# DLRM interaction and tower on one core: two lookups of the next unit moved between the gram steps, layer 3 and two transposed groups moved ahead of the third lookup

## The chip, the cores and the metric

One core of a Trainium2 chip runs the whole kernel. The metric is the device time of one execution in microseconds (us), lower is better. A number of repeated executions gives a median and a spread; one further execution is profiled, and all rows below come from that one.

## The reference

For 2048 samples there is a dense vector of 128 floats and 26 embedding vectors of 128 floats, each picked by an index from a table of its own (1,000 to 125,000 rows). The 27 vectors of a sample are multiplied pairwise, the 351 distinct products are put behind the dense vector, and a three-layer tower follows.

```python
combined = jnp.concatenate([dense[:, None, :], embeddings], axis=1)     # 2048 x 27 x 128
interactions = jnp.einsum('bfd,bgd->bfg', combined, combined)
iu, ju = jnp.triu_indices(27, k=1)
z = jnp.concatenate([dense, interactions[:, iu, ju]], axis=1)           # 128 + 351
h = jnp.concatenate([z, dense], axis=1)                                 # 607
h = jnp.maximum(h @ W_top1 + b_top1, 0.0)                               # 512
h = jnp.maximum(h @ W_top2 + b_top2, 0.0)                               # 256
y = h @ W_top3                                                          # 1
```

## The kernel before

The 2048 samples are eight **units** (u = 0 to 7) of 256 samples, each of two **tiles** (t = 0, 1) of 128. A unit needs 26 embedding vectors per sample in a transposed layout `embT` (128 features on the partitions), and gets them in two ways.

- Sixteen tables are **gathered**. GpSimd issues one indirect DMA per table and tile (L337), 32 per unit and 256 in all, into `emb[t]`. They stand in groups of four vectors, four groups per tile. TensorE turns a group by four transposes into a bank of `tp` (`turn(u, t, g)`, L685), and ScalarE copies it into `embT` (`turned(u, t, g)`, L480).
- Ten small tables of 1000 rows are **looked up** by matmul. VectorE makes a one-hot array `hot` from the float indices in eight instructions (`make_hot(v, k)`, L378), TensorE multiplies it by the high and low part of the table in 16 matmuls into a bank of `op` (`look_up(v, k)`, L667), ScalarE copies the bank out (`looked_up(v, k)`, L480). There are two `hot` buffers and two `op` banks, used in turn. The indices come by DMA in five chunks per unit (L214), two tables each, and ScalarE turns a chunk into floats (`to_float(v, c)`, L491).

Then TensorE computes the **grams** of a unit in four steps of 128 small matmuls (`grams(u, t, b)`, L696), and ScalarE copies each out (`gram_out`, L480). SyncE writes the grams of the unit to DRAM (`write_gram`, L253 and L254) and reads them back in 15 transfers with the pair products on the partitions (`read_pairs`, L183). ScalarE and VectorE split them in a high and a low part (`cut_pairs`, L537 by way of L480, and L430). The tower of unit u-1 runs within the gram steps of unit u: `layer_1` in two halves and `layer_2` (L676), `layer_3` (L778), with `hidden_1`, `hidden_2`, `result` on ScalarE and `cut_h` on VectorE.

Every engine runs an order written out by hand; the engines meet only at semaphores. The body of one unit from 1 to 6 on TensorE is: `grams(u,0,0)`, `turn(u,1,2)`, `layer_1(u-1,0)`, `grams(u,0,1)`, `turn(u,1,3)`, `layer_1(u-1,1)`, `grams(u,1,0)`, `layer_2(u-1)`, `grams(u,1,1)`, then the ten lookups of unit u+1 with six `turn`s of unit u+1 after lookups 1, 2, 4, 5, 7, 9, and `layer_3(u-1)`. Unit 0 has no tower yet and already makes lookups 0 and 1 of unit 1 between its gram steps. Unit 7 has no lookups after it. It ends in a tail that writes and reads its own grams and runs its tower.

These waits matter below. `turn` waits for the gathered group in `emb`. `grams(u, t, 0)` waits until ScalarE has copied all that it reads from `op` and from the groups of its tile:

```python
if b == 0:
    wait_of_parity(pe, tp_free, number(u, t, NG - 1))
    wait_of_parity(pe, op_free, (u + 1) * NX - 1)
```

`look_up(v, k)` waits for `hot` and for the copy of lookup k-2 (`op_free`). `make_hot(v, k)` waits for lookup k-2 (`op_full`) and for the floats of its chunk (`idx_float`). ScalarE copies lookups 0 and 1 of the next unit only after the last gram copy `gram_out(u,1,1)`, since `embT` is a single buffer.

Of the kernel before, what the change touches and what calls it, by code (L numbers as in the profile page):

```python
# [10 lines left out]
def dlrm_tower_kernel(nc, dense, ids, ids_hot, tables, tables_hot, w_top1, b_top1, w_top2, b_top2, w_top3, scratch, out):  # L11
# [10 lines left out]
    NX = len(tables_hot)  # L22
# [36 lines left out]
    with ctx:  # L59
# [134 lines left out]
        def last_gram(t):  # L194

            return flat(gram[:, :, :])[:, t * F * Q:(t + 1) * F * Q].rearrange("p (f q) -> p f q", q=Q)

        T_AFTER = {1: (0, 0), 2: (0, 1), 4: (0, 2), 5: (0, 3), 7: (1, 0), 9: (1, 1)}
        FLOAT_AFTER = {1: 2, 3: 3, 5: 4}
        FLOAT_OF_1 = {2: 3, 5: 4}  # L200
# [277 lines left out]
        def _(act):  # L478
# [3 lines left out]
            def to_float(v, c):  # L482
                if v == U:
                    return
                ids_of = idx_hot[c][0:VP, :]
                if v == 0:
                    act.wait_ge(s_spread, c + 1)
                    nc.scalar.activation(ids_of, spread[c][0:VP, :], ACT.Identity, bias=less_row[0:VP, :]).then_inc(idx_float, 1)
                    return
                act.wait_ge(s_idx_hot[c], 16 * (v + 1))  # L490
                nc.scalar.activation(ids_of, ids_of.bitcast(i32), ACT.Identity, bias=less_row[0:VP, :]).then_inc(idx_float, 1)  # L491
# [20 lines left out]
            def turned(u, t, g):  # L512
                vectors = GROUPS[g]
                n = number(u, t, g)
                of_b = embT[:, t, 0:P * F].rearrange("p (b f) -> p f b", f=F)
                if g == 0:
                    act.wait_ge(s_dense, 16 * (u + 1))
                    copy(of_b[:, 0, :].rearrange("p (j q) -> p j q", q=Q), denseT[:, :, t * Q:(t + 1) * Q])
                act.wait_ge(tp_full[n % 2], n // 2 + 1)
                copy(of_b[:, 1 + vectors[0]:2 + vectors[-1], :],  # L520
                     tp[n % 2][:, 0:len(vectors) * P].rearrange("p (f b) -> p f b", b=P)).then_inc(tp_free[n % 2], 1)
# [49 lines left out]
            def result(u):  # L571
                act.wait_ge(l3_full, u + 1)
                copy(y[:, u * TILES:(u + 1) * TILES], wp[1][:, 0:TILES]).then_inc(y_done, 1)
# [8 lines left out]
            for k in range(NX + 2):  # L582
# [4 lines left out]
                if k >= 2:  # L587
                    looked_up(0, k - 2)
                    if k - 2 in T_AFTER:
                        turned(0, *T_AFTER[k - 2])  # L590
            to_float(1, 0)
            act.wait_ge(s_small, 32)
            for u in range(U):
                if u + 1 == U:
                    gram_out(u, 0, 0)
                    turned(u, 1, 2)
                    hidden_1(u - 1, 0)
                    gram_out(u, 0, 1)
                    turned(u, 1, 3)
                    hidden_1(u - 1, 1)  # L600
                    gram_out(u, 1, 0)
                    hidden_2(u - 1)
                    gram_out(u, 1, 1)
                    result(u - 1)
                    cut_tile_0()
                    act.wait_ge(s_scratch, (U + 1) * 32)
                    for read in READS[1::2]:
                        read_last(act, read, 1, s_pairs_tile_1[read[3]])
                    for c in range(ZC):
                        cut_tile_1(c)  # L610
                    break
                gram_out(u, 0, 0)
                if u == 0:
                    cut_piece(0)
                    cut_piece(2)
                turned(u, 1, 2)
                if u:
                    hidden_1(u - 1, 0)
                else:
                    to_float(1, 1)  # L620
                gram_out(u, 0, 1)
                turned(u, 1, 3)
                if u:
                    hidden_1(u - 1, 1)
                else:
                    cut_piece(1)
                    to_float(1, 2)
                gram_out(u, 1, 0)
                if u:
                    hidden_2(u - 1)  # L630
                else:
                    cut_piece(3)
                    cut_piece(4)
                gram_out(u, 1, 1)
                if u:
                    to_float(u + 1, 1)
                floats = FLOAT_AFTER if u else FLOAT_OF_1
                for k in range(NX):
                    looked_up(u + 1, k)
                    if k in T_AFTER:  # L640
                        turned(u + 1, *T_AFTER[k])
                    if k in floats:
                        to_float(u + 1, floats[k])
                    elif k == NX - 3:
                        to_float(u + 2, 0)
                    if u == 0 and k == 1:
                        cut_piece(5)
                    if k == PAIRS_AFTER:
                        cut_pairs(u)
                if u:  # L650
                    result(u - 1)
            last_tower()
            act.wait_ge(y_done, U - 1 + TILES)
            act.dma_start(out, y[:, :]).then_inc(s_out, 16)
# [3 lines left out]
        def _(pe):  # L658
            def look_up(v, k):
                n = v * NX + k  # L660
                pe.wait_ge(hot_made, n + 1)
                wait(pe, op_free[n % 2], (n - 2) // 2 + 1)
                if v == 0:
                    pe.wait_ge(tab_lo_done, k + 1)
                for c in range(VC):
                    for part_of in (tab_hi, tab_lo):
                        last = nc.tensor.matmul(op[n % 2][:, 0:N], part_of[:, k, c, :], hot[n % 2][:, c, :],  # L667
                                                start=(c == 0 and part_of is tab_hi),
                                                stop=(c == VC - 1 and part_of is tab_lo))
                last.then_inc(op_full[n % 2], 1)  # L670
# [17 lines left out]
            def grams(u, t, b):  # L688
# [3 lines that stand above are left out]
                wait(pe, gp_free[b], u * TILES + t)  # L692
                for q in range(QB):
                    for j in range(J):
                        at = (j * Q + b * QB + q) * F
                        last = nc.tensor.matmul(gp[b][32 * j:32 * j + 32, q * F:(q + 1) * F],  # L696
                                                embT[:, t, at:at + 32], embT[:, t, at:at + F], start=True, stop=True)
                last.then_inc(gp_full[b], 1)
# [54 lines left out]
            def layer_1(u, a):  # L753
                if a == 0:
                    pe.wait_ge(w_lo_done, PIECES)
                    pe.wait_ge(dense_cut, u + 1)
                    pe.wait_ge(pairs_cut, u + 1)
                    wait(pe, h2_done, u * M2)
                else:
                    wait(pe, y_done, u)  # L760
                for i in range(2):
                    last = block_1(u, 2 * a + i)
                last.then_inc(l1_full, 1)
# [28 lines left out]
            for k in range(NX):  # L792
                look_up(0, k)
                if k in T_AFTER:
                    turn(0, *T_AFTER[k])
            for u in range(U):
                if u + 1 == U:
                    grams(u, 0, 0)
                    turn(u, 1, 2)
                    layer_1(u - 1, 0)  # L800
                    grams(u, 0, 1)
                    turn(u, 1, 3)
                    layer_1(u - 1, 1)
                    grams(u, 1, 0)
                    layer_2(u - 1)
                    grams(u, 1, 1)
                    layer_3(u - 1)
                    last_dense()
                    keep_busy()
                    break  # L810
                grams(u, 0, 0)
                if u:
                    turn(u, 1, 2)
                    layer_1(u - 1, 0)
                else:
                    look_up(1, 0)
                    turn(0, 1, 2)
                grams(u, 0, 1)
                turn(u, 1, 3)
                if u:  # L820
                    layer_1(u - 1, 1)
                grams(u, 1, 0)
                if u:
                    layer_2(u - 1)
                else:
                    look_up(1, 1)
                grams(u, 1, 1)
                for k in range(NX):
                    if u or k > 1:
                        look_up(u + 1, k)  # L830
                    if k in T_AFTER:
                        turn(u + 1, *T_AFTER[k])
                if u:
                    layer_3(u - 1)
            last_tower()


# [63 lines left out]
```

## Time and profile before

| | |
|---|---|
| median of 3 executions | 371.67 us (369.67 to 373.4) |
| the profiled execution | 369.34 us |
| its span, first to last instruction | 367.5 us |
| mean granted TensorE clock | 0.981 |
| TensorE matmul busy | 333.6 us (91%) |
| TensorE weight load busy | 317.2 us (86%) |
| GpSimd busy | 255.3 us (69%) |
| ScalarE busy | 213.3 us (58%) |
| VectorE busy | 192.0 us (52%) |

The profiled execution's time is 1.84 us more than its span, and 2.33 us less than the median. Engines in the rows are PE (TensorE matmul), PEld (its weight loads), DVE (VectorE), ACT (ScalarE), POOL (GpSimd) and SP (SyncE, whose DMA issues are SPq). Matmuls overlap in the pipeline, so the start of one to the start of the next tells more than a duration. Instructions that issue a DMA on SyncE aren't counted as busy.

### The profile page before, as it was taken

What the parts mean: (1) busy time and instruction counts of PE and PEld (TensorE: products, weight loads), DVE (VectorE), ACT (ScalarE), POOL (GpSimd) and SP (SyncE); (2) the same over time, 40 slices, a digit from 0 to 9 for tenths busy, and PEclk for the clock granted to TensorE, in tenths of its full rate; (3) what the DMA queues carried; (4) which work ended last, traced back from release to release, by engine and by line L of the source; (5) the groups of instructions that cost most, each with busy time, mean ns of one, the idle gap of its engine ahead of it and who ended that gap; (6) DMA issues with size and microseconds to landing.
All of it is one profiled execution on the core that took longest, in us unless ns stands there. A gap on an engine that the chain in (4) does not pass through costs nothing.

```text
span 367.5 us, 14538 instructions
## 1 busy us (share of the span) xinstructions
PE 333.6 (91%) x6331; PEld 317.2 (86%) x6331; DVE 192.0 (52%) x710; ACT 213.3 (58%) x304; POOL 255.3 (69%) x264
## 2 busy tenths in 40 slices
PE   3886767899999989998999999998999999998997
PEld 1876657898899979997999889997899889997996
DVE  5999453674168622873168523872178523850111
ACT  5696554675366734784476745774377644763422
POOL 6787777777777777777777777777777777773000
PEclk9999986999999999999999999999999999998999
DMA  7975752763256324552365325553265225411230
GB/s 219 250 183 161 217 158 53 265 174 93 75 202 150 109 73 148 153 165 82 74 211 161 102 64 184 136 152 84 68 214 157 84 61 191 108 50 40 90 99 1
DMA packets 34240, 48.36 MB, mean 132 GB/s; under 512 B 19770, under 2 KB 21690, under 8 KB 34177
## 3 DMA queue, kind: packets, MB, share of 16 engines
q1 hardware_dynamic: 25084, 30.53, 27.0%
q0 software_dynamic: 8192, 16.79, 18.1%
q8 instruction: 50, 0.82, 0.9%
q10 hardware_dynamic: 901, 0.11, 0.2%
q14 instruction: 13, 0.11, 0.1%
HBM read 36.91 MB, written 10.49 MB: 129 GB/s over the span
## 4 chain that ended last, share of the span: by engine, by line
PE 49%; POOL 31%; issue 12%; DMA 5%; DVE 2%; ACT 1%; POOLq 0%; SPq 0%
POOL emb L337 31%; PE op L667 20%; PE wp L676 12%; PE gp L696 8%; PE tp L685 4%; DMA emb<-in_tbl,idx 4%; PE gp L724 2%; DVE hot L378 1%; DMA more<-in_W_top 1%; DMA idx<-in_ids 1%; PE wp L778 0%; POOLq L59 0%; DVE w_lo L389 0%; PE op L709 0%; PE wp L748 0%
## 5 line engine op out<-in xcount | busy, mean ns | idle before, releaser
L337 POOL DMA_INDIRECT emb<-in_tbl,idx x256 | 254.4, 994 | 79.5 <-issue 76.5
L378 DVE TENSOR_SCALAR hot<-idx_hot 125x256 fp32r<-125x256 f32 x640 | 149.2, 305 | 68.1 <-PE op L667 56.4
L667 PE MATMUL op<-hot,tab_hi 125*128 125x256 f32 x640 | 164.9, 296 | 7.9 <-DVE hot L378 6.9
L667 PE MATMUL op<-hot,tab_lo 125*128 125x256 f32 x640 | 159.6, 287 | 0.0
L667 PEld LDWEIGHTS op<-hot,tab_hi 125*128 125x128 f32 x640 | 124.9, 195 | 10.4 <-DVE hot L378 8.5
L667 PEld LDWEIGHTS op<-hot,tab_lo 125*128 125x128 f32 x640 | 125.1, 196 | 0.0
L480 ACT ACTIVATE embT<-tp 128x512 f32<-128x512 f32 x64 | 82.6, 1291 | 8.8 <-PE tp L685 8.7
L480 ACT ACTIVATE embT<-op 128x256 f32<-128x256 f32 x80 | 55.8, 700 | 41.4 <-PE op L667 40.1
L696 PE MATMUL gp<-embT 128*32 128x27 f32 x4096 | 54.7, 196 | 8.5 <-issue 5.1
L696 PEld LDWEIGHTS gp<-embT 128*32 128x32 f32 x4096 | 45.8, 110 | 18.0 <-issue 13.1
L480 ACT ACTIVATE gram<-gp 128x432 f32<-128x432 f32 x32 | 30.1, 939 | 47.2 <-PE gp L696 47.2
L685 PE MATMUL tp<-ident,emb 128*128 128x128 f32 x256 | 39.7, 277 | 10.1 <-DMA emb<-in_tbl,idx 9.9
L400 DVE SCALAR_TENSOR_TENSOR h_lo<-wp,h_hi 128x512 fp32r<-128x512 f32 x14 | 9.7, 692 | 68.4 <-ACT h_hi L563 63.9
L685 PEld LDWEIGHTS tp<-ident,emb 128*128 128x128 f32 x256 | 28.9, 140 | 12.0 <-DMA emb<-in_tbl,idx 11.5
L491 ACT ACTIVATE idx_hot<-idx_hot,less_row 125x512 f32<-125x512 int32 x35 | 24.2, 691 | 0.0
L676 PE MATMUL wp<-pairs_hi,wz_hi 117*128 117x256 f32 (+1 forms) x84 | 24.1, 287 | 0.0
L676 PE MATMUL wp<-pairs_lo,wz_hi 117*128 117x256 f32 (+1 forms) x84 | 24.1, 287 | 0.0
L676 PE MATMUL wp<-pairs_hi,wz_lo 117*128 117x256 f32 (+1 forms) x84 | 24.1, 287 | 0.0
L563 ACT ACTIVATE h_hi<-wp 128x512 fp32r<-128x512 f32 x14 | 8.4, 598 | 20.3 <-PE wp L676 20.3
L676 PEld LDWEIGHTS wp<-pairs_lo,wz_hi 117*128 117x128 f32 (+1 forms) x84 | 16.6, 197 | 0.0
L676 PE MATMUL wp<-h_hi,w_hi 128*128 128x256 f32 x56 | 16.3, 291 | 0.2 <-DVE h_lo L400 0.2
L676 PEld LDWEIGHTS wp<-pairs_hi,wz_hi 117*128 117x128 f32 (+1 forms) x84 | 16.5, 196 | 0.0
(103 smaller groups left out, 269.8 us busy)
## 6 DMA issues: line engine op xcount, KB each, us to landing
idx_hot<-in_ids_hot SPq DMA_DIRECT2D x35, 256.0 KB
scratch<-gram SPq DMA_DIRECT2D x7, 864.0 KB
emb<-in_tbl,idx POOLq DMA_INDIRECT x256
scratch<-gram SPq DMA_DIRECT2D x7, 416.0 KB
spare<-scratch SPq DMA_DIRECT2D x77, 27.0 KB
emb<-in_tbl SPq DMA_DIRECT2D x4, 448.0 KB
gram<-in_tbl SPq DMA_DIRECT2D x3, 448.0 KB
spare<-in_tbl SPq DMA_DIRECT2D x3, 448.0 KB
```

Of the source, the lines that this page charges most:

```text
L337: nc.gpsimd.indirect_dma_start(emb[t][:, f, :], None, tables[f], bass.IndirectOffsetOnAxis(ap=idx[:, u * TILES + t, f:f + 1], axis=0),).th ...
L378: last = nc.vector.tensor_scalar(hot[n % 2][:, c, :], ids_of, float(c), None, ALU.is_equal)
L400: nc.vector.scalar_tensor_tensor(flat(h_lo[:, half, :]), wp[a][:, :], 0.0, flat(h_hi[:, half, :]).bitcast(fp32), ALU.max, ALU.subtract).th ...
L480: return nc.scalar.activation(dst, src, ACT.Copy)
L491: nc.scalar.activation(ids_of, ids_of.bitcast(i32), ACT.Identity, bias=less_row[0:VP, :]).then_inc(idx_float, 1)
L563: nc.scalar.activation(flat(h_hi[:, half, :]), wp[a][:, :], ACT.Relu).then_inc(h_hi_done, 1)
L667: last = nc.tensor.matmul(op[n % 2][:, 0:N], part_of[:, k, c, :], hot[n % 2][:, c, :], start=(c == 0 and part_of is tab_hi), stop=(c == VC ...
L676: last = nc.tensor.matmul(o, w, x, start=(i == 0), stop=(i == len(all_) - 1))
L685: last = nc.tensor.transpose(tp[n % 2][:, i * P:(i + 1) * P], emb[t][:, f, :], ident[:, :])
L696: last = nc.tensor.matmul(gp[b][32 * j:32 * j + 32, q * F:(q + 1) * F], embT[:, t, at:at + 32], embT[:, t, at:at + F], start=True, stop=True)
L724: nc.tensor.transpose(gp[i % 2][:, 0:P], ident[:, :], ident[:, :])
```

## The change

In every unit from 1 to 6, TensorE makes lookup 0 of the next unit after the second half of `layer_1` and lookup 1 after `layer_2`. After the last gram step come `layer_3`, then the transposed groups (0, 0) and (0, 1), then lookups 2 to 9 with the other four groups at their places. ScalarE turns chunk 1 of the next unit's indices into floats ahead of the second gram copy, where it did so after the fourth, and copies the result of `layer_3` after lookup 2, where it did so at the unit's end. ScalarE's order of lookup copies and group copies is unchanged. Unit 0's TensorE order changes only in that both transposed groups come ahead of lookup 2. The first lookups (unit 0), the last unit, VectorE, GpSimd and SyncE keep their orders. No instruction is added or removed.

```diff
+        T_WITH = {0: (0, 0), 1: (0, 1), 4: (0, 2), 5: (0, 3), 7: (1, 0), 9: (1, 1)}
         T_AFTER = {1: (0, 0), 2: (0, 1), 4: (0, 2), 5: (0, 3), 7: (1, 0), 9: (1, 1)}
         FLOAT_AFTER = {1: 2, 3: 3, 5: 4}
@@ ScalarE @@
                 turned(u, 1, 2)
                 if u:
                     hidden_1(u - 1, 0)
-                else:
-                    to_float(1, 1)
+                to_float(u + 1, 1)
                 gram_out(u, 0, 1)
...
                 gram_out(u, 1, 1)
-                if u:
-                    to_float(u + 1, 1)
                 floats = FLOAT_AFTER if u else FLOAT_OF_1
                 for k in range(NX):
                     looked_up(u + 1, k)
                     if k in T_AFTER:
                         turned(u + 1, *T_AFTER[k])
+                    if u and k == 2:
+                        result(u - 1)
...
-                if u:
-                    result(u - 1)
@@ TensorE @@
                 if u:
                     layer_1(u - 1, 1)
+                    look_up(u + 1, 0)
                 grams(u, 1, 0)
                 if u:
                     layer_2(u - 1)
-                else:
-                    look_up(1, 1)
+                look_up(u + 1, 1)
                 grams(u, 1, 1)
+                if u:
+                    layer_3(u - 1)
                 for k in range(NX):
-                    if u or k > 1:
+                    if k > 1:
                         look_up(u + 1, k)
-                    if k in T_AFTER:
-                        turn(u + 1, *T_AFTER[k])
-                if u:
-                    layer_3(u - 1)
+                    if k in T_WITH:
+                        turn(u + 1, *T_WITH[k])
```

## Rows read from the trace of the kernel before

**Rows 1.** Page, parts 1 and 2: busy time of the engines, and the granted clock in 40 slices.

```profile
PE 333.6 (91%) x6331; PEld 317.2 (86%) x6331; DVE 192.0 (52%) x710; ACT 213.3 (58%) x304; POOL 255.3 (69%) x264
...
PEclk9999986999999999999999999999999999998999
```

**Rows 2.** Waits of GpSimd and TensorE: who for whom, total us, times, longest.

```profile
POOL emb L337 <- issue: 76.5, 251, 0.3
...
POOL emb L337 <- PE tp L685: 1.2, 4, 0.3
...
PE tp L685 <- DMA emb<-in_tbl,idx: 9.9, 9, 2.1
```

**Rows 3.** Timeline of GpSimd: the first and last of the 256 gathers (start, us).

```profile
3.17 1.11 POOL L337 DMA_INDIRECT emb<-in_tbl,idx  x1 [1.77 <-DMA idx<-in_ids]
...
334.39 0.94 POOL L337 DMA_INDIRECT emb<-in_tbl,idx  x1 [0.30 <-issue]
```

**Rows 4.** Timeline of TensorE: tile 1's groups 2 (units 3, 5, 6, 7), 3 (unit 3).

```profile
168.56 0.55 PE L685 MATMUL tp<-ident,emb 128*128 128x128 f32 x3 [1.39 <-DMA emb<-in_tbl,idx]
...
173.74 0.55 PE L685 MATMUL tp<-ident,emb 128*128 128x128 f32 x3
...
250.29 0.55 PE L685 MATMUL tp<-ident,emb 128*128 128x128 f32 x3 [0.96 <-DMA emb<-in_tbl,idx]
...
291.10 0.55 PE L685 MATMUL tp<-ident,emb 128*128 128x128 f32 x3 [0.81 <-DMA emb<-in_tbl,idx]
...
333.18 0.66 PE L685 MATMUL tp<-ident,emb 128*128 128x128 f32 x4 [1.68 <-DMA emb<-in_tbl,idx]
```

**Rows 5.** Timeline of TensorE in unit 0's body: last gram step, lookup 2, end.

```profile
59.97 2.00 PE L696 MATMUL gp<-embT 128*32 128x27 f32 x128
...
63.60 0.36 PE L667 MATMUL op<-hot,tab_hi 125*128 125x256 f32 x1 [1.05 <-ACT embT L480]
...
82.62 0.60 PE L685 MATMUL tp<-ident,emb 128*128 128x128 f32 x4
83.78 0.41 PE L696 MATMUL gp<-embT 128*32 128x27 f32 x27 [0.56 <-ACT embT L480]
```

**Rows 6.** Timeline of TensorE in unit 2's body: last gram step to the next unit.

```profile
140.79 1.72 PE L696 MATMUL gp<-embT 128*32 128x27 f32 x128
142.44 0.39 PE L667 MATMUL op<-hot,tab_hi 125*128 125x256 f32 x1
...
146.37 0.60 PE L685 MATMUL tp<-ident,emb 128*128 128x128 f32 x4
...
149.09 0.37 PE L667 MATMUL op<-hot,tab_hi 125*128 125x256 f32 x1
...
164.01 0.60 PE L685 MATMUL tp<-ident,emb 128*128 128x128 f32 x4
164.45 0.95 PE L778 MATMUL wp<-w,spare 128*128 128x1 f32 x8
165.33 0.26 PE L696 MATMUL gp<-embT 128*32 128x27 f32 x7
```

**Rows 7.** Timeline of ScalarE: last gram copies in units 0 and 2, floats of chunk 2.

```profile
62.02 0.93 ACT L480 ACTIVATE gram<-gp 128x432 f32<-128x432 f32 x1 [3.80 <-PE gp L696]
...
143.16 0.95 ACT L480 ACTIVATE gram<-gp 128x432 f32<-128x432 f32 x1 [1.42 <-PE gp L696]
...
148.35 0.70 ACT L491 ACTIVATE idx_hot<-idx_hot,less_row 125x512 f32<-125x512 int32 x1
```

**Rows 8.** Timeline of VectorE in unit 2's body: one-hot of lookup 4.

```profile
149.15 1.88 DVE L378 TENSOR_SCALAR hot<-idx_hot 125x256 fp32r<-125x256 f32 x8 [0.70 <-ACT idx_hot L491]
```

**Rows 9.** Windows: stretch, us, each engine's busy us, granted clock, DMA share, GB/s.

```profile
334.20:337.50 3.30, 3.30 (x18) 3.30 (x18) 0.00 (x0) 0.86 (x1) 0.94 (x1) 0.51 0.18 45
```

**Rows 10.** Timeline of SyncE's queue, unit 2's body: reads of the pairs.

```profile
149.15 6.47 SPq L183 DMA_DIRECT2D spare<-scratch  x15
```

**Rows 11.** Timeline of ScalarE, unit 2's body: the copy of those pairs.

```profile
162.29 0.84 ACT L480 ACTIVATE pairs_hi<-spare 118x768 fp32r<-118x768 f32 x1
```

More of the change, by code:

```diff
@@ L824, in _ @@
                     layer_2(u - 1)
-                else:
-                    look_up(1, 1)
+                look_up(u + 1, 1)
                 grams(u, 1, 1)
-                for k in range(NX):
-                    if u or k > 1:
-                        look_up(u + 1, k)
-                    if k in T_AFTER:
-                        turn(u + 1, *T_AFTER[k])
                 if u:
                     layer_3(u - 1)
+                for k in range(NX):
+                    if k > 1:
+                        look_up(u + 1, k)
+                    if k in T_WITH:
+                        turn(u + 1, *T_WITH[k])
             last_tower()
```

## The prediction

> **What bounds the kernel now.** TensorE is busy 91% of the span, so I first asked whether it is the bound. The waits say that it is not alone. GpSimd has 251 pauses of 0.3 us between one gather and the next that nothing releases, and waited for TensorE only 1.2 us in four such pauses, none longer than the ordinary 0.3 [rows 2]. So it never stops, though its busy share is only 69% [rows 1]: the pause is part of every gather. From the first gather at 3.17 to the last at 334.39 there are 255 steps, 1.299 us each, or 41.6 us for a unit's 32 [rows 3]; from unit 3 on it is a little less, as the dates below show. TensorE, on the other hand, waited nine times, 9.9 us in all, for gathered rows [rows 2].
>
> Where it waited is what matters. In the bodies of units 3, 5, 6 and 7 it stood before the transposes of tile 1's group 2, for 1.39, 0.96, 0.81 and 1.68 us [rows 4]. The four bodies between the first and the last of these dates take (333.18 - 168.56) / 4 = 41.16 us each. GpSimd sets these dates, and TensorE comes to each of them about 1 us early. The two are nearly balanced: GpSimd's path first, TensorE's about 1 us a unit behind it. The last date, 333.18, fixes the end: after it come 34.3 us of the last unit's gram steps, transfers and tower (367.5 - 333.18), in which the change alters no order.
>
> So TensorE's slack can be counted. From the group 3 transposes of unit 3 at 173.74 to the date 333.18 are 159.44 us, of which 0.96 + 0.81 + 1.68 = 3.45 us were waits for gathers. The bodies of units 3, 4, 5 and 6 lie in between. If the change adds `a` us of TensorE time to a body, the last date moves by 4a - 3.45, if that is above zero. Ahead of it, unit 2's body has the wait of 1.39 us in front of 168.56 [rows 4], which covers `a` up to 1.39.
>
> **The change part by part.** Nothing is added or removed, so all costs are covers lost or won.
>
> *Lookups 0 and 1 ahead of the gram steps.* Before, they followed the last gram step, and the ScalarE work that comes first there (gram copy, copies of lookups 0 and 1) lay beside them. Now lookup 2 needs bank 0 of `op`, whose copy stands behind the last gram copy on ScalarE. Unit 0 shows this chain already: gram step starts 59.97, ScalarE's gram copy 62.02, lookup 2 at 63.60 after a wait of 1.05 us for ScalarE [rows 5, 7]. So lookup 2 starts 1.58 us behind the gram copy's start. The gram copy starts 2.05 us (unit 0) to 2.37 us (unit 2: 143.16 - 140.79) behind the start of the gram step [rows 5 to 7]; I take the middle, 2.21. Two lookups take 146.37 - 142.44 = 3.93 us, one 1.97 [rows 6]. From the start of the last gram step to lookup 3, counting the two moved lookups, the changed order needs 3.93 + 2.21 + 1.58 + 1.97 = 9.69 us. Before it needed 149.09 - 140.79 = 8.30 us [rows 6]. That is +1.39 us (1.23 with 2.05, 1.55 with 2.37). It already holds `layer_3` and the second group of transposes, which lie within the ScalarE chain. If the chain were not late at all, only `layer_3` would be new in this stretch, 165.33 - 164.45 = 0.88 us [rows 6]; that is the lower end.
>
> *`layer_3` away from the end of the body.* It stood between the last transposes and the next gram step, which waits for the copy of lookup 9. Before, transposes to gram step took 165.33 - 164.01 = 1.32 us [rows 6]. Unit 0 has no `layer_3` and took 83.78 - 82.62 = 1.16 us, of them 0.56 waiting for ScalarE [rows 5]. So moving 0.88 us out of this place gives back only 0.16 us: the lookup's copy is late next.
>
> *The one-hot of lookup 4.* It waited 0.70 us for ScalarE's floats of chunk 2 [rows 8], which begin at 148.35, two copies and a group after the gram copy [rows 7]. Between lookups 2 and 3 there are no transposes any more, so lookup 4 has less to hide behind. VectorE takes 1.88 us for a one-hot [rows 8] and a lookup 1.97 [rows 6]. Ends 0 and 0.60 us (the busy time of a group of transposes [rows 6]); I take 0.15, since 1.88 still fits under 1.97 but for the latencies.
>
> *The rest.* The float of chunk 1 (0.7 us by the row of its like [rows 7]) goes where ScalarE waits for a gram step anyway; behind it queues the second gram copy, for which nothing on TensorE waits until a unit's body later. I put it at 0, and at most 0.7 if that wait were gone. `result` is tiny and passed by nothing urgent: 0. Index loads for chunk 1 on SyncE come right behind the pair reads, a gram phase ahead of use: 0. Groups (0,0) and (0,1) ahead of lookup 2 have rows that landed long ago, since GpSimd is then at work on the next groups in order: 0. VectorE makes two one-hots earlier, in a stretch where it idled; its total is unchanged, and so, I assume, is any toll on the gathers. Unit 0's body waits at the same ScalarE chain as before: 0.
>
> The pairs need a look. The gram write starts one pair of lookups later (3.93 us), so the reads issued from 149.15 to 155.62 [rows 10] end at 159.6. ScalarE takes the pairs at 162.29 [rows 11], and at about 163.7 in the new order. The distance of 6.7 us shrinks to 4.1; a landing within that costs nothing.
>
> Sum: a = 1.39 - 0.16 + 0.15 = **1.38 us**, with ends 0.88 - 0.16 = 0.7 and 1.55 - 0.16 + 0.60 = 2.0. The last date moves by 4 x 1.38 - 3.45 = **+2.07 us**.
>
> *The clock.* Right after the wait of 1.68 us the granted clock was 0.51 for 3.30 us, 334.20 to 337.50 [rows 9], which is the 1.2 GHz level. At the 2.4 GHz level the same matmuls would take 3.30 x 0.51 = 1.68 us, so the drop costs 1.62 us. The shorter waits, 1.39 us and below, left the slices around them at 9 [rows 1, 4]. If TensorE comes late to the last date, that wait is gone, and I take it that the drop goes with it: **-1.62 us**. This bears on the Trainium skill, "TensorE: Matmul & The Clock Gate", Part 1: The HAM clock gate, which says that the gate follows how busy the array has been, low after idling and full after sustained work. By that rule the drop vanishes; if it were chance, the sum would be 1.62 us higher.
>
> Total: 2.07 - 1.62 = +0.45 us, that is 369.34 + 0.45 = 369.79 us for an execution like the profiled one. That one was 2.33 us below the median, so against the median the forecast is 371.67 + 0.45 = **372.1 us**, no change that can be measured. A measurement of this kernel tells about 1%, 3.7 us, from nothing.
>
> **The rivals.**
>
> *TensorE becomes the bound (slower).* Place: lookup 2 and lookup 4 of each body, at the ScalarE chain. If `a` is 1.9 and the clock still drops somewhere near the end, 4 x 1.9 - 3.45 = 4.15, plus 0.5 of unit 2's body beyond its 1.39, makes +4.7 us: 376.3. It decides from a = 1.7 with the drop, or a = 2.0 without it. For it speak the gaps that unit 0 shows at both places; against it, that each gap was read once and the gram copy started soonest there.
>
> *GpSimd keeps the lead (a little faster).* If the ScalarE chain is not late and a stays at 0.7 to 0.9, the last date stands at 333.18 and TensorE waits 0.6 us or less of the 1.68. With the drop gone the time is 371.67 - 1.6 = 370.1; with the drop it is unchanged, 371.7.
>
> *The clock drop stays.* By chance of when it falls, the same delay without its refund: 371.67 + 2.07 = 373.7.
>
> *The pairs come late.* If they landed more than 4.1 us after the last issue, ScalarE would stand at `cut_pairs`, and lookups 8 and 9 behind it. At 1 us a unit over six units beyond the slack, this adds about 4 us to the forecast: 376. Against it: the row of unit 2 shows no wait of ScalarE ahead of the pairs [rows 11].
>
> **How the numbers follow.** The forecast case has a chance of 0.50; the drop stays 0.13; GpSimd keeps the lead 0.17; TensorE the bound 0.14; late pairs 0.03; something that gains over 1%, such as faster gathers because the one-hots spread out, 0.03. All but the last three lie within 1%; of TensorE's case a little falls within it too, and of the drop's case a little beyond. That gives faster 0.04, same 0.80, slower 0.16. The range reaches from GpSimd's case less half a microsecond of scatter, 369.5, to near TensorE's case, 375.8.
>
> **What would show each step.** GpSimd's gathers must still run without a stop, the last at about 334.4. The transposes of tile 1's group 2 must show shorter waits or none in units 4 to 7, and the last should start at 333 to 335.5. Lookup 2 should wait for ScalarE in each body, some 0.3 to 0.7 us, and the first gram step of a unit some 0.5 us. The clock in slices 36 and 37 should be 9. The forecast is wrong if gathers start to wait, if gram steps themselves change length, or if ScalarE waits for the pairs.

## The result, and the profile after

The changed kernel is a little slower. The median of its executions is 374.11 us (371.36 to 382.18, 21 runs), that of the kernel before beside it 372.32 us (368.87 to 376.94, 21 runs). The ratio is 1.0055 with a 95% interval of 1.0028 to 1.0082, that is +2.0 us (1.0 to 3.1). In a second measurement it was 1.0074 (1.0029 to 1.0118), +2.8 us. Both kernels have some slower executions, and the ratios leave out those more than 1.5% above the fastest of their kernel. The forecast was 372.1 us, +0.45 us, in a range of 369.5 to 375.8. The result lies in the range and within the 1% called no change, but it is four to six times the forecast movement; below, the sum is taken apart term by term.

The first profiled execution of the changed kernel took 382.18 us, far above its median. So the rows below come from the profile of the second measurement of the same kernel (375.96 us, span 374.2 us, median there 375.37). The profile of before belongs to an execution of 369.34 us, about 3 us below that kernel's medians. The two spans therefore differ by 6.7 us, more than the kernels do, and I compare stretches, not ends.

Page of the changed kernel, parts 1 and 2, as in [rows 1]:

```profile
PE 337.2 (90%) x6331; PEld 318.6 (85%) x6331; DVE 189.8 (51%) x710; ACT 211.0 (56%) x304; POOL 256.0 (68%) x264
...
PEclk9999986999999999999999989999999999999999
```

Its waits, as in [rows 2] (total us, times, longest):

```profile
POOL emb L338 <- issue: 77.1, 253, 0.3
...
PE op L665 <- DVE hot L379: 11.2, 8, 3.4
PE gp L694 <- issue: 6.4, 4, 2.2
PE gp L694 <- ACT embT L481: 5.1, 8, 1.4
PE tp L683 <- DMA emb<-in_tbl,idx: 3.3, 4, 1.7
```

GpSimd still pauses 0.3 us between gathers and for nothing else. TensorE's 9.9 us of waits for gathered rows [rows 2] have fallen to 3.3 us, and all of those lie in the first 42 us. In their place stand more waits for ScalarE (5.1 us against 0.6, the new hole at each first gram step) and for nothing that the profile shows ("issue", 6.4 us against 5.1).

First and last gather, as in [rows 3]:

```profile
3.04 1.11 POOL L338 DMA_INDIRECT emb<-in_tbl,idx  x1 [1.64 <-DMA idx<-in_ids]
...
334.95 1.03 POOL L338 DMA_INDIRECT emb<-in_tbl,idx  x1 [0.30 <-issue]
```

The gathers run at the same pace, 331.91 us from first to last against 331.22 [rows 3]. But the transposes that take them, tile 1's group 2 in units 3, 6 and 7, no longer wait, as they did in [rows 4]:

```profile
172.16 0.66 PE L683 MATMUL tp<-ident,emb 128*128 128x128 f32 x4
...
299.17 0.66 PE L683 MATMUL tp<-ident,emb 128*128 128x128 f32 x4
...
339.89 0.66 PE L683 MATMUL tp<-ident,emb 128*128 128x128 f32 x4
```

Before, TensorE stood waiting at 333.18 for rows [rows 4]. Now it comes at 339.89 to rows whose last gather was issued at about 330. TensorE has become the bound.

**Inside a body.** TensorE in unit 2's body, last gram step to lookup 2, then lookup 4, and the first gram step of unit 3 (answers to [rows 6]):

```profile
148.66 1.55 PE L694 MATMUL gp<-embT 128*32 128x27 f32 x128
150.14 1.05 PE L776 MATMUL wp<-w,spare 128*128 128x1 f32 x8
151.06 1.07 PE L683 MATMUL tp<-ident,emb 128*128 128x128 f32 x8
152.15 0.35 PE L665 MATMUL op<-hot,tab_hi 125*128 125x256 f32 x1
...
156.47 0.39 PE L665 MATMUL op<-hot,tab_hi 125*128 125x256 f32 x1 [0.25 <-DVE hot L379]
...
169.38 0.60 PE L683 MATMUL tp<-ident,emb 128*128 128x128 f32 x4
170.53 0.26 PE L694 MATMUL gp<-embT 128*32 128x27 f32 x9 [0.54 <-ACT embT L481]
```

ScalarE in the same stretch (answers to [rows 7]):

```profile
150.59 0.91 ACT L481 ACTIVATE gram<-gp 128x432 f32<-128x432 f32 x1 [2.90 <-PE gp L694]
151.30 1.21 ACT L481 ACTIVATE embT<-op 128x256 f32<-128x256 f32 x2
152.28 0.50 ACT L481 ACTIVATE embT<-denseT 128x128 f32<-128x128 f32 x1
152.54 1.29 ACT L481 ACTIVATE embT<-tp 128x512 f32<-128x512 f32 x1
153.59 0.68 ACT L492 ACTIVATE idx_hot<-idx_hot,less_row 125x512 f32<-125x512 int32 x1
```

Lookup 2 starts 1.56 us behind the gram copy (152.15 - 150.59; forecast 1.58) and 3.49 us behind the gram step (forecast 3.79). `layer_3` and eight transposes nearly fill this time, so that TensorE shows no wait at lookup 2 here. The end is as in unit 0 before: 170.53 - 169.38 = 1.15 us (forecast 1.16). Lookup 4 lost 0.25 us (forecast 0.15).

**The bodies.** Windows, one for each body of units 2 to 6, from the first gram step to the next unit's (stretch, us, busy us of the engines, granted clock, DMA share, GB/s). The changed kernel:

```profile
129.49:170.53 41.04, 39.88 (x785) 38.00 (x786) 21.41 (x86) 24.44 (x36) 31.28 (x33) 1.00 0.44 129
170.53:211.79 41.26, 39.48 (x785) 37.72 (x786) 21.64 (x86) 24.42 (x36) 31.30 (x33) 1.00 0.45 129
211.79:256.43 44.64, 41.41 (x785) 39.43 (x785) 21.19 (x87) 24.41 (x36) 34.16 (x35) 0.96 0.43 124
256.43:297.72 41.29, 40.17 (x785) 37.99 (x786) 21.28 (x85) 24.46 (x36) 31.35 (x33) 1.00 0.43 128
297.72:338.68 40.96, 39.64 (x785) 37.76 (x786) 20.70 (x81) 23.91 (x35) 29.29 (x30) 1.00 0.32 97
```

The kernel before:

```profile
124.60:165.33 40.73, 39.15 (x785) 37.87 (x785) 21.26 (x86) 24.73 (x36) 31.12 (x32) 1.00 0.45 129
165.33:206.48 41.15, 39.43 (x786) 38.00 (x785) 21.81 (x86) 24.80 (x36) 31.40 (x33) 1.00 0.44 130
206.48:247.47 40.99, 39.92 (x785) 38.12 (x784) 21.81 (x87) 24.76 (x36) 31.25 (x32) 1.00 0.48 130
247.47:288.46 40.99, 39.58 (x786) 38.03 (x785) 21.46 (x86) 24.72 (x36) 31.22 (x33) 1.00 0.44 130
288.46:329.56 41.10, 39.66 (x786) 38.07 (x785) 20.53 (x80) 24.22 (x35) 31.34 (x33) 1.00 0.33 98
```

The lengths look alike but are made of different things. Before, unit 1's gram steps began at 83.78 and unit 7's at 329.56; of these 245.78 us, 4.26 were waits for rows in the bodies (1.10 in unit 2, the other three in [rows 4]) and 2.12 were "issue" gaps. That leaves 239.40, or **39.90 us a body**. After, it is 338.68 - 88.62 = 250.06 us with no wait for rows, 3.20 us of "issue" gaps and 1.53 us of slower clock: 245.33, or **40.89 us a body**. The change costs TensorE 0.99 us a body.

The first profile of the changed kernel, the one of 382.18 us, agrees: from 92.24 to 344.61 are 252.37 us, of them 3.84 in gaps and 2.55 for a slower clock, which leaves 41.00 us a body. The two spans differ by 6.7 us in three places: unit 1 starts 4.84 us later, the six bodies take 4.28 us more, and the last unit 2.4 us less, mainly since its wait and its slow clock are gone.

One body stands out. TensorE at its start, unit 4:

```profile
211.79 1.47 PE L694 MATMUL gp<-embT 128*32 128x27 f32 x121 [0.53 <-ACT embT L481]
215.50 0.26 PE L694 MATMUL gp<-embT 128*32 128x27 f32 x7 [2.25 <-issue]
```

Seven matmuls before the end of a gram step TensorE stands 2.25 us, waiting for nothing shown. Then the granted clock falls, and the first half of layer 1 takes 4.53 us where 3.00 is usual. In the same gram step of the profile of before there is a gap of 0.58 us.

**Unit 0's body.** TensorE at lookups 2 and 4, and the next unit's first gram step (answers to [rows 5]):

```profile
65.49 0.35 PE L665 MATMUL op<-hot,tab_hi 125*128 125x256 f32 x1 [0.94 <-ACT embT L481]
...
72.94 0.58 PE L665 MATMUL op<-hot,tab_hi 125*128 125x256 f32 x1 [3.38 <-DVE hot L379]
...
88.62 0.27 PE L694 MATMUL gp<-embT 128*32 128x27 f32 x9 [0.54 <-ACT embT L481]
```

Lookup 4 waited 3.38 us, against 1.50 before, and its 16 matmuls then took 3.69 us at a lower clock, against 2.18. Unit 1 began 4.84 us later than in the profile of before. Some of that may have another source: weights for the tower landed later too, VectorE taking them at 70.45 against 67.12. But the wait is no accident of this profile. In the five kept profiles in which both groups stand ahead of lookup 2 in unit 0, lookup 4 waited 1.92 to 3.38 us and unit 1 began at 88.6 on average (86.35 to 92.24). In the nine with unit 0's order of before, one with the changed order elsewhere among them, it waited 0.90 to 1.99 us and unit 1 began at 85.1 (83.68 to 87.05).

### The profile page after: what moved, and what is told of

Same layout as the page of the kernel before. It is cut to its first block, busy times and chain, and to the rows that moved or that the text cites. A ratio compares the mean times of both kernels' runs of the same rounds, so it can differ in the third digit from the quotient of the medians.

```text
span 380.3 us, 14538 instructions
## 1 busy us (share of the span) xinstructions
PE 339.8 (89%) x6331; PEld 321.1 (84%) x6331; DVE 189.5 (50%) x710; ACT 211.6 (56%) x304; POOL 259.3 (68%) x264
## 4 chain that ended last, share of the span: by engine, by line
PE 70%; ACT 8%; POOL 7%; issue 6%; DVE 5%; DMA 4%; SPq 0%; DVEq 0%
PE op L665 30%; PE wp L674 17%; PE gp L694 14%; POOL emb L338 7%; ACT embT L481 6%; PE tp L683 5%; DVE hot L379 4%; DMA emb<-in_tbl,idx 2%; PE gp L722 2%; ACT gram L481 1%; DMA more<-in_W_top 1%; ACT idx_hot L492 1%; DMA idx<-in_ids 1%; DVE tab_lo L384 0%; DVE w_lo L390 0%
## 5 line engine op out<-in xcount | busy, mean ns | idle before, releaser
L338 POOL DMA_INDIRECT emb<-in_tbl,idx x256 | 258.5, 1010 | 79.4 <-issue 77.1
L665 PE MATMUL op<-hot,tab_lo 125*128 125x256 f32 x640 | 161.5, 290 | 0.0
L665 PEld LDWEIGHTS op<-hot,tab_hi 125*128 125x128 f32 x640 | 127.2, 199 | 13.5 <-DVE hot L379 10.8
L665 PEld LDWEIGHTS op<-hot,tab_lo 125*128 125x128 f32 x640 | 127.4, 199 | 0.0
L481 ACT ACTIVATE embT<-op 128x256 f32<-128x256 f32 x80 | 54.7, 704 | 34.5 <-PE op L665 32.5
L683 PEld LDWEIGHTS tp<-ident,emb 128*128 128x128 f32 x256 | 29.8, 146 | 10.8 <-DMA emb<-in_tbl,idx 10.1
L674 PEld LDWEIGHTS wp<-pairs_hi,wz_lo 117*128 117x128 f32 (+1 forms) x84 | 16.6, 198 | 0.0
```

The source lines that it names most:

```text
L338: nc.gpsimd.indirect_dma_start(emb[t][:, f, :], None, tables[f], bass.IndirectOffsetOnAxis(ap=idx[:, u * TILES + t, f:f + 1], axis=0),).th ...
L481: return nc.scalar.activation(dst, src, ACT.Copy)
L674: last = nc.tensor.matmul(o, w, x, start=(i == 0), stop=(i == len(all_) - 1))
L683: last = nc.tensor.transpose(tp[n % 2][:, i * P:(i + 1) * P], emb[t][:, f, :], ident[:, :])
```

## The experiments

Four kernels ran together on one chip. First the changed kernel again, the second measurement, whose rows stand above: ratio 1.0074 (1.0029 to 1.0118).

> The changed kernel once more, to have a profile that is like most executions. Theory 1 (GpSimd and TensorE nearly balanced, the change makes TensorE's body of a unit 0.6 to 1.4 us longer and TensorE overtakes GpSimd): +1 to +3 us against the kernel before, no or few waits for gathered rows in units 2 to 7, bodies of 40.6 to 41.4 us. Rival (GpSimd still sets the pace, the loss comes from the clock or from instruction supply): waits for gathered rows stay at about 1 us a unit and the last gather ends the chain.

The first theory holds in its signs: bodies of 40.9 to 41.3 us but for unit 4's, no waits for rows from unit 1 on. The rival has a share in it, since gaps and clock in the bodies are 4.7 us.

**The floats alone.**

```diff
-                else:
-                    to_float(1, 1)
+                to_float(u + 1, 1)
                 gram_out(u, 0, 1)
...
-                if u:
-                    to_float(u + 1, 1)
```

> The kernel before with only the floats of chunk 1 moved ahead of the second gram copy. Theory 1: this part costs nothing, within 0.3% of before. Rival (ScalarE's order in the gram steps matters, the second gram copy comes late and holds up the fourth step's chain): +0.5 to +0.7 us a body, about 1% slower.

Measured 371.61 us, ratio 1.0000 (0.9962 to 1.0037). This part costs nothing that can be measured. Its profile holds a surprise all the same: the bodies of units 1 to 6 had no waits for rows, though TensorE's order is that of before. Gaps took 5.39 us and a slower clock 1.54 us there. Without them the body is (332.54 - 85.59 - 5.39 - 1.54) / 6 = 40.00 us. So gaps of about 1 us a body are enough to bring the old order, too, to the edge between the two bounds.

**Layer 3 back at the end of the body.**

```diff
                 grams(u, 1, 1)
-                if u:
-                    layer_3(u - 1)
                 for k in range(NX):
...
+                if u:
+                    layer_3(u - 1)
```

> The changed kernel with layer 3 and its result back at the end of the unit's body. The 0.88 us of layer 3 no longer cover the wait of lookup 2 for ScalarE, and cover again the wait of the next gram step. Theory 1: lookup 2 waits some 1 us, the first gram step does not wait; the body is 0.1 to 0.3 us longer than in the changed kernel, time +0 to +2 us against it. Rival (the hole at the first gram step is what costs): 0.5 us a body better than the changed kernel, back at before.

Measured 376.07 us, ratio 1.0120 (1.0073 to 1.0166) to before, some 1.7 us over the changed kernel on the same chip, though the intervals overlap. TensorE at lookup 2 of unit 2's body:

```profile
152.23 0.36 PE L665 MATMUL op<-hot,tab_hi 125*128 125x256 f32 x1 [0.89 <-ACT embT L481]
```

The hole is 0.89 us, about what `layer_3` takes, and the hole at the next gram step is gone. Without gaps and slower clock a body is (340.05 - 88.82 - 3.36 - 1.54) / 6 = 41.06 us. The rival falls: it is the chain behind the last gram step that costs, not the hole at the first one.

**Layer 3 alone.**

```diff
                 grams(u, 1, 1)
+                if u:
+                    layer_3(u - 1)
                 for k in range(NX):
                     if u or k > 1:
                         look_up(u + 1, k)
                     if k in T_AFTER:
                         turn(u + 1, *T_AFTER[k])
-                if u:
-                    layer_3(u - 1)
```

> The kernel before with only layer 3 and its result moved to behind the last gram step; lookups and transposed groups stay. Theory 1: the body pays 0.88 us there and gets back 0.16 us at its end, +0.7 us a body, so TensorE's slack of about 0.9 us a body is nearly used up: +0 to +1 us. Rival (TensorE is the bound already): +4 us (six bodies at 0.7).

Measured 374.86 us, ratio 1.0067 (1.0026 to 1.0107), +2.5 us. I expected 0 to +1. A body without waits for rows (2.68 us), gaps (5.27) and slower clock (1.42) is (338.73 - 85.20 - 9.37) / 6 = 40.69 us, +0.79, as expected. The sum over the bodies was not: less of it was covered than the 3.45 us of slack that I had counted in one profile. This one profile can't say why, since GpSimd was late in it as well: its last gather was issued at 338.35, against 334.39 [rows 3], 3.4 of these 4.0 us being lost by the 65th gather. TensorE at the end of unit 2's body:

```profile
171.12 0.60 PE L685 MATMUL tp<-ident,emb 128*128 128x128 f32 x4
...
172.25 0.33 PE L696 MATMUL gp<-embT 128*32 128x27 f32 x17 [0.53 <-ACT embT L480]
```

This is the end term alone: 1.13 us, against 1.32 with `layer_3` in between [rows 6]. Moving 0.88 us away from here returns 0.19 us.

**Who sets the pace.** Two pairs, on one chip. In the first, GpSimd gathers for unit 0 only, and the later units work on unit 0's rows.

```diff
-            for u in range(U):
+            for u in range(1):
                 for t in range(TILES):
...
-                pe.wait_ge(s_emb[t][g], (u + 1) * 16 * len(vectors))
+                pe.wait_ge(s_emb[t][g], 16 * len(vectors))
```

> The kernel before in which GpSimd gathers rows for unit 0 only; the later units turn unit 0's rows again, so 224 of 256 gathers are left out. It shows TensorE's own pace. Theory 1: bodies of about 40.0 us or a little less, total 5 to 12 us below before. Rival (TensorE is the bound already, the gathers are hidden): within 1%.

> The changed kernel with the same left out: rows gathered for unit 0 only. The difference to the kernel before with the same left out, divided by six bodies, is what the change adds to a body on TensorE: theory 1 says 0.6 to 1.4 us (4 to 8 us in all). Rival (the change adds nothing on TensorE, its loss lies in the gathers): both within 0.3%.

Before without later gathers: 359.98 us (355.25 to 362.04, 4 runs), 12.4 us below before; no ratio is on record for it. Changed: 357.10 us (356.81 to 359.26, 4 runs), ratio 0.9607 (0.9542 to 0.9672) to the full kernel before. I expected the changed one 4 to 8 us slower than its partner; it was not slower at all. Compared by the bodies of unit 2, which have no clock change, it is 38.22 us for the changed one against 39.33 - 1.60 (a gap) = 37.73 us for its partner, so the change still adds 0.49 us, half of what it adds beside the gathers. But the profile of the partner shows 10.3 us of "issue" waits ahead of gram matmuls, that of the changed one 4.5 us, and these gaps outweigh it. With four runs each, of which the first scatter over 7 us, the pair's totals don't settle more.

TensorE's gram step in unit 2, changed kernel without gathers:

```profile
125.20 1.28 PE L694 MATMUL gp<-embT 128*32 128x27 f32 x128 [0.53 <-ACT embT L481]
```

and with them:

```profile
129.49 1.73 PE L694 MATMUL gp<-embT 128*32 128x27 f32 x128 [0.53 <-ACT embT L481]
```

The same 128 matmuls take 1.28 us instead of 1.73. From the start of a gram step to the next instruction it is 1.21 us instead of 1.66; over unit 2's four steps 4.87 us instead of 6.95, which is most of what the gathers cost TensorE in a body, besides waits. What they disturb there is not shown.

In the second pair the gathers stay and TensorE is relieved: 48 of 72 matmuls of layers 1 and 2 are left out for units 0 to 5.

```diff
+            def products(o, terms, few=False):
...
+                if few:
+                    for i, (w_hi, w_lo, x_hi, x_lo) in enumerate(terms):
+                        last = nc.tensor.matmul(o, w_hi, x_hi, start=(i == 0), stop=(i == len(terms) - 1))
+                    return last
...
+                return products(wp[m // 2][:, m % 2 * N:(m % 2 + 1) * N], terms, u < U - 2)
```

> The kernel before with layers 1 and 2 of the tower computed from the high parts alone for units 0 to 5 (48 of 72 matmuls left out, 5.7 us of TensorE a body; unit 6's and 7's towers are whole). All gathers stay. Theory 1 (GpSimd sets the pace of before): TensorE waits 5 us more a body for gathered rows, and the time falls by less than 2 us, with some lost again to the clock. Rival (TensorE sets it): 25 us or more faster.

> The changed kernel with the same left out (layers 1 and 2 from high parts alone for units 0 to 5). Theory 1: with TensorE relieved the change has no effect any more, the time is that of the kernel before with the same left out, within 0.5%. Rival (the change slows the gathers or the tail): it keeps its 2 us behind it.

Before, relieved: 371.51 us, ratio 0.9998 (0.9958 to 1.0039). Changed, relieved: 372.23 us, ratio 0.9986 (0.9946 to 1.0027). Their waits of TensorE for rows, first the one on the order of before:

```profile
PE tp L689 <- DMA emb<-in_tbl,idx: 22.0, 15, 2.5
```

and on the changed order:

```profile
PE tp L687 <- DMA emb<-in_tbl,idx: 22.2, 13, 2.8
```

This is the firmest result. Taking 5.7 us a body from TensorE buys nothing: TensorE stands before the rows of nearly every unit, and the last gather goes out at 334.00, where it did at 334.39. So GpSimd's gathers are the floor of the kernel before. I had expected 5 us more of these waits a body; they grew by 12.1 us in all, and the rest of the relief went into "issue" gaps (16.4 us ahead of gram matmuls, against 5.1) and a lower granted clock (0.944 in the mean, against 0.981). With TensorE relieved the change shows no loss any more (at most 0.27% over the kernel before by the interval, where it was 0.55 and 0.74%; the two relieved kernels' medians differ by 0.7 us). So its loss lies in what TensorE has to do up to the last unit, and neither in slower gathers nor in the tail. The pair doesn't part the six bodies from unit 0's, since the relief covers a delay from either.

**The groups of transposes between the lookups again.**

```diff
-                    if k in T_WITH:
-                        turn(u + 1, *T_WITH[k])
+                    if k in T_AFTER:
+                        turn(u + 1, *T_AFTER[k])
```

> The changed kernel with the two groups of transposes back between the lookups: (0,0) ahead of lookup 2, (0,1) behind it, as before. Theory 1 (TensorE has no slack left, each uncovered 0.1 us a body counts): lookup 2 waits up to 0.4 us for ScalarE where it hardly waited, lookup 4 has its cover back; together within 0.2 us a body, -1 to +1 us against the changed kernel. Rival (the place of the groups is what makes the changed kernel slower): back at the kernel before, 2 us or more under the changed one.

Measured 376.41 us, ratio 1.0075 (1.0025 to 1.0125), as for the changed kernel on the other chip. In its profile unit 1 began at 85.22 and lookups 2 to 4 of unit 0's body took 8.1 us, against 11.0 in the changed kernel and 8.0 before. So the order of the groups bears on unit 0's stall, but the total didn't move within its 0.5%. Without waits for rows (0.72), gaps (3.72) and slower clock (3.89), a body is (339.70 - 85.22 - 8.33) / 6 = 41.02 us, as in the changed kernel. What the later start of unit 1 costs in the end stays open.

**One lookup instead of two.** If the lost cover is the cause, moving lookup 0 alone should be free, since lookup 1 still hides ScalarE's chain.

```diff
                 if u:
                     layer_1(u - 1, 1)
+                    look_up(u + 1, 0)
                 grams(u, 1, 0)
...
-                    if u or k > 1:
+                    if (u and k) or k > 1:
```

> The kernel before with only lookup 0 of the next unit moved behind the second half of layer 1; nothing else. Lookup 1 (1.97 us) now covers ScalarE's gram copy and copy of lookup 0 ahead of lookup 2, which take 3.5 to 3.9 us from the start of the last gram step. Theory 1 (the loss of the change is the lost cover, not the moving of a lookup): TensorE's body within 0.2 us of before, time within 0.3%. Rival (a lookup between gram steps costs by itself): +0.4 us a body or more, 1 to 2.5 us slower.

Measured 376.83 us, ratio 1.0101 (1.0022 to 1.0181). That is +3.8 us (0.8 to 6.8), more than even the rival's 1 to 2.5, and the cause is neither theory's. TensorE at lookup 2 of unit 3's body:

```profile
193.79 0.39 PE L667 MATMUL op<-hot,tab_hi 125*128 125x256 f32 x1 [1.52 <-DVE hot L378]
```

and VectorE:

```profile
191.91 0.29 DVE L378 TENSOR_SCALAR hot<-idx_hot 125x256 fp32r<-125x256 f32 x1 [8.76 <-ACT idx_hot L491]
```

With `to_float` of chunk 1 still behind the last gram copy, the one-hot of lookup 2 starts too late. I had left out the part of the change that I had costed at nothing. Moving a lookup ahead needs the floats moved with it.

**One lookup and later groups.** The same with tile 1's two groups behind the halves of layer 1 in units 1 to 7, on TensorE and ScalarE, so that TensorE wants GpSimd's rows 3 us later; first without the early floats, then with them.

```diff
                 if u:
+                    layer_1(u - 1, 0)
                     turn(u, 1, 2)
-                    layer_1(u - 1, 0)
...
                 grams(u, 0, 1)
+                if u:
+                    layer_1(u - 1, 1)
                 turn(u, 1, 3)
                 if u:
-                    layer_1(u - 1, 1)
+                    look_up(u + 1, 0)
                 grams(u, 1, 0)
```

> The kernel before with only lookup 0 of the next unit moved (behind the second half of layer 1, ahead of the third gram step), and the two groups of tile 1 moved behind the halves of layer 1, in units 1 to 7. Lookup 1 stays behind the last gram step and covers ScalarE's copies there; lookup 0 covers the copy of the last group. GpSimd's rows are wanted 3 us later. Theory 1 (both engines bound the time, each by its own slack): no waits for rows, TensorE's body stays at about 40.0 us and the last rows end sooner in the tail, 2 to 4 us faster than before. Rival (GpSimd's last gather fixes the end whatever TensorE does): within 0.3% of before; or instruction supply gaps take the gain.

Measured 383.05 us, ratio 1.0245 (1.0163 to 1.0326): well off the expectation. Waits for VectorE's one-hot were 15.2 us in all, 0.9 to 1.3 us of it in each body, and the last unit held stands of 1.36 and 2.53 us and a slower clock.

> The previous kernel but one (lookup 0 moved, tile 1's groups behind the halves of layer 1) with the floats of chunk 1 ahead of the second gram copy, as in the changed kernel. In it lookup 2 waited 0.9 to 1.3 us a body for VectorE, whose one-hot waited for these floats. Theory 1 (the late floats were that loss, and lookup 1 covers ScalarE's chain): lookup 2 waits under 0.3 us, TensorE's body without supply gaps is 39.8 to 40.3 us, no waits for rows, time from 1% under before to equal. Rival (a lookup between gram steps costs by itself, or the last unit's later groups cost what they save): 0.5% or more slower than before.

Measured 376.63 us, ratio 1.0108 (1.0038 to 1.0178). TensorE at lookup 2 and the transposes ahead of it, unit 2's body:

```profile
147.08 0.60 PE L682 MATMUL tp<-ident,emb 128*128 128x128 f32 x4
147.44 0.36 PE L664 MATMUL op<-hot,tab_hi 125*128 125x256 f32 x1
```

No wait: lookup 2 follows 0.36 us behind the transposes. This body, which has no gap, takes 165.99 - 126.02 = 39.97 us, against 39.90 before and 40.89 in the changed kernel; the bodies of units 1, 3, 4 and 5, less their gaps and waits, take 40.20, 39.86, 39.96 and 40.02. So a lookup between gram steps costs a body nothing when the chain behind the last gram step stays covered, as the first theory says. Its time forecast fails: the kernel is 1.1% slower all the same. TensorE reached the last unit no sooner (334.16, against 329.56 before), unit 6's body having a gap of 1.60 us and a lower clock behind it, and that last unit ran badly:

```profile
345.91 1.08 PE L693 MATMUL gp<-embT 128*32 128x27 f32 x104 [1.36 <-issue]
...
349.24 0.54 PE L693 MATMUL gp<-embT 128*32 128x27 f32 x24 [2.26 <-issue]
```

The first of these is called "issue", but it is the wait for the copy of the last group, which ScalarE made just then:

```profile
344.63 1.18 ACT L480 ACTIVATE embT<-tp 128x512 f32<-128x512 f32 x1
```

It ends at 345.81. This copy, now uncovered, the gap of 2.26 us and the lower clock behind it (0.50 from 349 to 354) outweigh what the later groups save. No version tried beats the kernel before.

## Why the prediction came out as it did

*What bounds the kernel.* Right. GpSimd is the floor (relieving TensorE by 5.7 us a body changes the time by less than 0.5%), TensorE close behind, and the change pushes it in front. But it pushes it further than forecast: the last date was to move from 333.18 to between 333 and 335.5, and in the profile it came at 339.89.

*Lookup stretch, +1.39 us.* Right in mechanism, 0.2 to 0.3 us too high in unit 2's body: the gram copy started 1.93 us behind the gram step, not 2.21. The sign named for it, a wait of 0.3 to 0.7 us at lookup 2 in each body, appeared only in unit 6's (0.32): elsewhere `layer_3` and the transposes fill ScalarE's chain, and the wait of 0.89 us shows once `layer_3` is taken away.

*End of the body, -0.16 us.* Right: -0.17 and -0.19 us.

*Lookup 4, +0.15 us.* 0.25 us in unit 2's body, no wait in the bodies of units 3 to 6.

*Their sum.* `a` was put at 1.38 and was 0.99, well within the ends 0.7 and 2.0. By the prediction's own formula 0.99 moves the last date by 4 x 0.99 - 3.45 = +0.51 us only, so the measured loss isn't explained by the formula.

*The clock, -1.62 us.* This is the term that failed. The drop at the last wait did go: the same half of layer 1 in the last unit took 3.01 us instead of 4.55. But a drop of 1.53 us came in unit 4's body behind a gap of 2.25 us. I had treated the refund as if the clock fell only there. Nor do the other executions show a refund: in the second measurement the granted clock was 0.9742 in the mean over the changed kernel's 12, and 0.9749 over 29 of the kernel before, where the loss of one drop like that of [rows 9] makes 3.30 x 0.49 / 367.5 = 0.0044. Without this term my sum was +2.07 us; measured were +2.0 and +2.8. I had given "the clock drop stays" (373.7 us) a chance of 0.13, and this is where the time came out, with the drop at another place.

*Gaps.* My sum had none, and counted 3.45 us of slack as if it were free for the change. Gaps that the waits for rows can absorb in the order of before add to TensorE's path in the changed one. The profile of before had only 2.12 us of them in its bodies; that with the early floats, on TensorE's order of before, had 5.39 and no slack left. The changed kernel had 3.20, layer 3 alone 5.27. This fits that layer 3 alone, with 4 x 0.79 - 3.45 below zero, still cost 2.5 us, but no experiment varied the gaps. The too high `a` and the missing gaps erred in opposite directions, so it is partly luck that +2.07 agrees with the measurement.

*Unit 0's body at nothing.* Wrong: lookup 4 stood 1.88 us longer in the profile and lost 1.5 us to the clock, and unit 1 began 3.4 us later in the mean of the profiles with both groups ahead. The step that failed is that unit 0's body waits only at the ScalarE chain; it also waits for VectorE's one-hot of lookup 4, which a group of transposes had partly covered. What it adds to the median isn't settled, as the kernel with the groups between the lookups was no faster.

*Floats, result and pairs at nothing.* The floats are free by themselves within 0.4% (1.0000), and needed for a moved lookup. The pairs were taken without a wait in every body, at 167.67 in unit 2's, as against [rows 11].

## What to carry to other kernels

Work that follows a step on one engine may be the cover for a chain on another; before moving it ahead, add up what comes first on the engine that frees its buffers, and see what is left to hide it. When two engines are balanced within 1 us in 41, slack read from one execution isn't free to spend: gaps that it absorbs today can show when it is gone. Relieve each engine in turn, with the other untouched, to learn which is the floor and through which of them a change acts.

## What the runs showed of the hardware

TensorE stood for 0.2 to 2.5 us at a time without a wait that the profile shows, mostly within a gram step, the densest stretch of its instructions. In most profiles the longest such gap in the bodies sat in the first gram step of unit 4: 2.25, 1.69, 2.18 and 1.78 us in the four kernels run together. In the profile of before that one was 0.58 us, and the longest, 1.09 us, sat in unit 1. Its cause was not tried.

The granted clock fell to the lower level (1.2 GHz) behind several stands of 1.6 to 3.4 us, and returned 3.3 us later in [rows 9]; the waits of 1.39 us and below [rows 4] were not followed by a drop. The length of the stand alone doesn't decide: after a gap of 1.62 us in unit 3 of the kernel with the groups between the lookups it fell (0.59 from 178 to 181 us), after that of 1.78 us in unit 4 of layer 3 alone it stayed at 1.00. The Trainium skill, "TensorE: Matmul & The Clock Gate", Part 1: The HAM clock gate, puts such drops down to how busy the array has been; the trace agrees in kind.

And a gram step of 128 small matmuls takes 1.21 us from its start to the next instruction in most steps without gathers, and 1.45 to 2.03 us beside them in the bodies. In the last unit of the complete kernels, after the last gather, it is 1.2 to 1.4 us again.
